# A fused attention and LoRA layer: x(0) loaded first, weights split in another order, first probabilities zeroed on ScalarE

## The chip, the cores and the metric

The kernel runs on the 8 cores of one Trainium2 chip, each with its own quarter of the work; the cores don't talk to each other. The metric is the device time of the slowest core in microseconds.

## The reference

The input x is 32 sequences of 512 rows of 256 numbers, all in float32. An attention layer with a window of 128 keys and a linear layer with gated low-rank parts follow each other, both on the layer-normed input and both added to it:

```python
def _L0_attn_ref(x, wq, wk, wv, wo, q_norm_w, k_norm_w):
    q = (x @ wq.T).reshape(B, T, H, HD)          # 16 heads of 64
    k = (x @ wk.T).reshape(B, T, KV, HD)         # 4 heads of 64
    v = (x @ wv.T).reshape(B, T, KV, HD)
    q = rmsnorm(q, q_norm_w)
    k = rmsnorm(k, k_norm_w)
    ...
    scores = jnp.einsum('bqhd,bkhd->bhqk', q, k) / jnp.sqrt(jnp.float32(HD))
    mask = (i >= j) & (i - j < WIN)
    attn = jax.nn.softmax(jnp.where(mask, scores, -jnp.inf), axis=-1)
    y = jnp.einsum('bhqk,bkhd->bqhd', attn, v).reshape(B, T, H * HD)
    return y @ wo.T

def _L0_ffn_ref(x, weight, gate_w, lora_U, lora_V):
    gate = jax.nn.softmax(xt @ gate_w.T, axis=-1)
    base = xt @ weight.T
    t = jnp.einsum('nh,erh->ner', xt, lora_U)
    lora = jnp.einsum('ne,eor,ner->no', gate, lora_V, t)
    return base + lora / 16

x = x + _L0_attn_ref(_layernorm(x), ...)
x = x + _L0_ffn_ref(_layernorm(x), ...)
```

## The kernel before

Each core takes 4 sequences, as 16 tiles of 128 rows (a tile is T below). A float32 matrix product is made of three fast ones: each operand is split into a high part (a rounded copy, written by ScalarE) and a low part (the rest, subtracted by VectorE), and TensorE adds high x high, low x high and high x low. So each weight goes through four steps once: its load by a DMA from SyncE's queue into w_plain, its high part (high_weights on ScalarE, L363), its low part (low_weights on VectorE, L538; w_o in two halves, low_o_weights, L549; w_v in low_lora_weights, L553), and then its use. The numbers of the weights are 0 and 1 for the first half of Q (one per 128 input columns), 2 for K and V, 3 for the second half of Q, 4 for the linear layer (w_ffn, which is centred first with means from TensorE, L937, and VectorE, L544), 5 for w_o, and 6 for w_v. The text writes w(3) for weight 3 and q(T,n) for half n of the queries of tile T.

Each engine runs one list of instructions in order, written out by hand in a function step(T), which is called for T = 0, 1, 2, ... and works on several tiles at once: at step T the tile T is loaded, centred, transposed and projected, tile T-1 has its keys and queries normed and transposed, tile T-2 has its scores, masks and exponentials, T-3 its probabilities normed and transposed and multiplied with the values, and T-4 to T-7 the output projection and the linear layer. An instruction waits on semaphores for its inputs, and everything behind it on the same engine waits too. The weights are split inside the first steps, by lines such as "if T == 1: low_weights(2)".

Names that the argument needs. On VectorE: x_statistics, x_mean_and_var and centre_x (layer norm of x, L558, L565, L572), low_x (L584), sum_q and sum_k (sums of squares q_ms and k_ms, L616 and L601), mask_and_max (L633, scores of the four groups 1, 2, 3, 0 go to soft with the mask added), inverse (rden, L640). On GpSimd: k_power and q_power (1/sqrt, L275 and L281), norm_q (L288), norm_probs (L312), norm_tails (L305). On ScalarE: high_x (L372), square_k, copy_q, square_q, store_kT (L401), store_qT (L426), exps (L434, each group four pairs of instructions). On TensorE: project_q, project_kv (three matmuls per 128 input columns, L834 to L836), transposes (L840, L888, L897), scores (L879), attend (L912, L920), and keep_busy (L975), matmuls of a constant matrix whose result nobody reads.

Groups 0 and 1 of scores(T) need qT of half 0, groups 2 and 3 that of half 1. The first probabilities' buffer soft[:, 0] and v_skew[:, 0] are zeroed once at the start, by GpSimd. The first norm_tails and the first stores of transposed probabilities write into the space of w_plain, so they wait until all weights are split.

## Time and profile before

| what | us |
|---|---|
| median of 3 runs | 308.07 |
| lowest and highest run | 307.19, 308.09 |
| the profiled execution | 306.73 |
| its span on the slowest core (7) | 304.9 |
| spans of the eight cores | 303.5 to 304.9 |

The span goes from the first to the last instruction of a core; the device time of the same execution is 1.8 us longer. Over the whole span TensorE is busy for 294.2 us (96%), ScalarE 243.8 (80%), GpSimd 211.0 (69%) and VectorE 204.0 (67%). A timeline gives the instructions in order of time, with the idle time of the engine ahead of one and who ended it in brackets.

### The profile page before, as it was taken

What the parts mean: (1) busy time and instruction counts of PE and PEld (TensorE: products, weight loads), DVE (VectorE), ACT (ScalarE), POOL (GpSimd) and SP (SyncE); (2) the same over time, 40 slices, a digit from 0 to 9 for tenths busy, and PEclk for the clock granted to TensorE, in tenths of its full rate; (3) what the DMA queues carried; (4) which work ended last, traced back from release to release, by engine and by line L of the source; (5) the groups of instructions that cost most, each with busy time, mean ns of one, the idle gap of its engine ahead of it and who ended that gap; (6) DMA issues with size and microseconds to landing.
All of it is one profiled execution on the core that took longest, in us unless ns stands there. A gap on an engine that the chain in (4) does not pass through costs nothing.

```text
span 304.9 us, 9199 instructions; the slowest of 8 cores (303.5 to 304.9 us)
## 1 busy us (share of the span) xinstructions
PE 294.2 (96%) x2914; PEld 259.6 (85%) x2914; DVE 204.0 (67%) x979; ACT 243.8 (80%) x840; POOL 211.0 (69%) x254
## 2 busy tenths in 40 slices
PE   6888999999999999999999999999999999999995
PEld 6766778889898989889898988989898988989984
DVE  5798758576765768576665868577567757675555
ACT  3589999888977888787988788788888978879432
POOL 5097999868869676767968676786867676755300
PEclk9999999999999999999999999999999999999999
DMA  6950000100001020200102021000101010000001
GB/s 141 285 161 17 22 3 3 48 7 17 21 3 54 2 69 4 60 11 9 48 2 71 1 83 44 19 19 3 52 3 54 1 44 14 14 24 19 8 11 53
DMA packets 11567, 11.61 MB, mean 38 GB/s; under 512 B 1664, under 2 KB 10752, under 8 KB 11520
## 3 DMA queue, kind: packets, MB, share of 16 engines
q1 hardware_dynamic: 11520, 11.03, 12.5%
q8 instruction: 24, 0.39, 0.5%
q14 instruction: 23, 0.19, 0.2%
HBM read 5.25 MB, written 2.10 MB: 24 GB/s over the span
## 4 chain that ended last, share of the span: by engine, by line
PE 85%; POOL 5%; issue 2%; DMA 2%; DVE 2%; ACT 1%; SPq 1%; POOLq 0%; ACTq 0%
PE ps L834 15%; PE ps L836 13%; PE ps L835 13%; PE ps L879 11%; PE ps L912 10%; PE ps L888 9%; PE ps L840 8%; PE ps L920 3%; PE ps L897 2%; DMA w_plain<-w_qkv 2%; POOL q_r L281 2%; POOL soft L312 1%; POOL q_raw L288 1%; DVE soft L633 1%; POOL k_r L275 1%
## 5 line engine op out<-in xcount | busy, mean ns | idle before, releaser
L434 ACT ACTIVATE soft<-soft,neg_max 128x160 f32<-128x160 f32 (+4 forms) x256 | 102.5, 411 | 9.6 <-DVE neg_max L633 9.6
L312 POOL TENSOR_TENSOR soft<-soft,rden 128x512 f32<-128x512 f32 x64 | 66.6, 1041 | 34.2 <-DVE rden L640 34.2
L633 DVE CUSTOM_DVE_ANT_0 soft<-ps,mask_band 128x160 f32<-128x160 f32 (+4 forms) x256 | 58.5, 300 | 19.0 <-PE ps L879 19.0
L281 POOL TENSOR_TENSOR q_r<-q_ms,minus_half 128x8 f32<-128x8 f32 x32 | 52.8, 1650 | 5.5 <-DVE q_ms L616 5.5
L434 ACT ACTIVATION_READ_ACCUMULATOR soft<-soft,neg_max 128x1 f32 x256 | 50.8, 198 | 0.0
L445 ACT ACTIVATE w_plain<-ps 128x512 f32<-128x512 f32 x64 | 37.6, 595 | 11.3 <-PE ps L888 11.3
L834 PE MATMUL ps<-wqkv_h,xT_h 128*128 128x512 f32 x96 | 40.9, 426 | 1.1 <-DVE xT_l L584 1.1
L888 PE MATMUL ps<-ident,soft 128*128 128x128 f32 x256 | 38.5, 273 | 0.7 <-POOL soft L312 0.7
L879 PE MATMUL ps<-kT,qT 64*128 64x160 f32 (+4 forms) x512 | 38.1, 297 | 0.7 <-ACT kT L401 0.6
L834 PE MATMUL ps<-wo_h,yT_h 128*128 128x256 f32 x128 | 38.7, 303 | 0.0
L836 PE MATMUL ps<-wqkv_l,xT_h 128*128 128x512 f32 x96 | 37.9, 395 | 0.0
L835 PE MATMUL ps<-wqkv_h,xT_l 128*128 128x512 f32 x96 | 37.9, 395 | 0.0
L879 PEld LDWEIGHTS ps<-kT,qT 64*128 64x128 f32 x512 | 34.3, 187 | 3.8 <-issue 3.0
L836 PE MATMUL ps<-wo_l,yT_h 128*128 128x256 f32 x128 | 36.1, 282 | 0.0
L835 PE MATMUL ps<-wo_h,yT_l 128*128 128x256 f32 x128 | 36.0, 281 | 0.0
L288 POOL TENSOR_TENSOR q_raw<-q_raw,q_r 128x512 f32<-128x512 f32 x32 | 33.7, 1054 | 1.4
L616 DVE TENSOR_REDUCE q_ms<-squares 128x8 f32<-128x520 f32 x32 | 21.8, 681 | 18.6 <-ACT squares L409 18.5
L305 POOL TENSOR_TENSOR w_plain<-soft,rden 128x128 f32<-128x128 f32 x64 | 24.8, 398 | 10.6 <-DVE rden L640 10.5
L912 PEld LDWEIGHTS ps<-w_plain,v_skew 128*64 128x64 f32 x512 | 27.6, 137 | 5.2 <-issue 4.8
L888 PEld LDWEIGHTS ps<-ident,soft 128*128 128x128 f32 x256 | 29.9, 140 | 2.5 <-issue 1.5
L912 PE MATMUL ps<-w_plain,v_skew 128*64 128x128 f32 x512 | 31.5, 276 | 0.1
L658 DVE COPY w_plain<-ps 128x512 f32<-128x512 f32 x16 | 11.1, 692 | 25.9 <-PE ps L897 25.9
(101 smaller groups left out, 661.0 us busy)
## 6 DMA issues: line engine op xcount, KB each, us to landing
v_skew<-v_own SPq DMA_DIRECT2D x28, 96.0 KB, 2.1
xs<-x SPq DMA_DIRECT2D x16, 128.0 KB, 2.8
out<-ob SPq DMA_DIRECT2D x16, 128.0 KB, 1.8
w_plain<-w_qkv SPq DMA_DIRECT2D x2, 512.0 KB, 7.7
w_plain<-w_o SPq DMA_DIRECT2D x1, 1024.0 KB, 11.3
v_skew<-v_own SPq DMA_DIRECT2D x28, 32.0 KB, 1.9
w_plain<-w_qkv SPq DMA_DIRECT2D x2, 256.0 KB, 4.2
w_plain<-w_ffn SPq DMA_DIRECT2D x1, 392.0 KB, 8.5
```

Of the source, the lines that this page charges most:

```text
L281: pool.tensor_tensor(q_r[:, T % DEEP, c], q_ms[:, T % DEEP, c], minus_half[:, 0:8], ALU.pow).then_inc(s_qr[n], 1)
L288: pool.tensor_tensor(q, q, q_r[:, T % DEEP, 8 * n:8 * n + 8].unsqueeze(2).to_broadcast([P, 8, HD]), ALU.mult).then_inc(s_qn[n], 1)
L312: pool.tensor_tensor(chunk, chunk, rden[:, T % DEEP, g].unsqueeze(3).to_broadcast([P, 2, 2, P]), ALU.mult).then_inc(s_pn[g], 1)
L434: last = nc.scalar.activation(probs, probs, ACT.Exp, bias=neg_max[:, T % DEEP, g, half, i:i + 1], scale=-1.0, accum_out=den[:, T % DEEP, g ...
L445: nc.scalar.activation(pT[:, T % 2, g].rearrange("p i e q -> p (i e q)"), ps[:, B_PT[g]], ACT.Copy).then_inc(s_ps[g], 1)
L633: last = nc.vector.tensor_tensor_reduce(soft_of(T, g, half)[:, SPAN * i + begin:SPAN * (i + 1)], ps[:, B_S[g][half], 2 * P * i + begin:2 * ...
L834: nc.tensor.matmul(out, stat_h, mov_h, start=first, stop=False, skip_group_check=onto_ended)
L835: nc.tensor.matmul(out, stat_l, mov_h, start=False, stop=False, skip_group_check=onto_ended)
L836: return nc.tensor.matmul(out, stat_h, mov_l, start=False, stop=last, skip_group_check=onto_ended)
L879: last = nc.tensor.matmul(ps[:, B_S[g][half], 2 * P * i + begin:2 * P * i + SPAN], qT[rows, T % 2, p, n], kT[rows, p, keys + begin:keys + ...
L888: last = nc.tensor.transpose(ps[:, B_PT[g], at:at + P], soft_of(T, g, half)[:, QUARTER + P * i:QUARTER + P * (i + 1)], ident[:])
L912: last = nc.tensor.matmul(ps[HD * half:HD * half + HD, B_Y + n, P * p:P * p + P], v_skew[:, T % DEEP, m, cols], pT[:, T % 2, CHUNKS * p + ...
```

## The change

SyncE loads x(0) before all weights; w_v (weight 6), which was loaded first, now comes behind x(1) and ahead of w_ffn. ScalarE zeroes the first probabilities by copying a column of zeros, broadcast, where GpSimd had a memset; GpSimd sets that column. On VectorE the statistics of x(0) and its centring come ahead of the low parts of weights 1 and 0, its low part between them; the low part of weight 2 moves behind sum_q(0,0) and centre_x(1); the first half of w_o moves from the front of step 2 behind the masks of tile 0, and w_v from step 1 to step 2. On ScalarE high_x(0) comes between weights 1 and 0, the squares of q(0,0) ahead of weight 2, w_o behind kT(0), w_ffn behind the second qT of tile 0, and w_v after it. TensorE's keep_busy blocks change from 14 and 9 to 7 and 5, with blocks of 4 and 1 ahead of the second query projection and the K,V projection of tile 0.

```diff
--- before.py
+++ after.py
@@ -106,7 +106,7 @@
 
         ident, bar_later, bar_earlier, share = (sb(n, [P, P]) for n in ("ident", "bar_later", "bar_earlier", "share"))
         mask_band = sb("mask_band", [P, SPAN])
-        minus_half = sb("minus_half", [P, HEADS])
+        minus_half, zero = sb("minus_half", [P, HEADS]), sb("zero", [P, 1])
 
         xs = sb("xs", [P, WIDE, DIM])
@@ -168,6 +168,7 @@
...
         s_kv, s_q = sem("kv_projected"), [sem(f"q{n}_projected") for n in range(2)]
         s_ksq, s_kms, s_kr, s_kn, s_kt, s_kT = (sem(n) for n in ("k_squared", "k_summed", "k_rms_done", "k_normed", "k_transposed", "kT_stored"))
+        s_zeroed_column = sem("zero_column_set")
         s_v, s_zero, s_vs = sem("values_stored"), sem("zeroed"), [sem(f"values_skewed{n}") for n in range(DEEP)]
@@ -242,15 +243,14 @@
...
                 store(T - 12)
                 skew_values(T - 7)
-                if T == 0:
-                    load_weight(6)
+                if T == 1:
                     load_weight(1)
                     load_weight(0)
                     load_norm_weights()
-                if T == 1:
                     load_weight(3)
                     load_weight(2)
                 if T == 2:
+                    load_weight(6)
                     load_weight(4)
                     load_weight(5)
@@ -314,13 +314,11 @@
...
                 pool.memset(v_skew[:, 0], 0.0).then_inc(s_zero, 1)
 
-            def zero_probs():
-                pool.memset(soft[:, 0], 0.0).then_inc(s_zero, 1)
-
             pool.memset(ident[:], 0.0).then_inc(s_const, 1)
             pool.memset(bar_later[:], 0.0).then_inc(s_const, 1)
             pool.memset(bar_earlier[:], 0.0).then_inc(s_const, 1)
             pool.memset(minus_half[:], -0.5).then_inc(s_const, 1)
+            pool.memset(zero[:], 0.0).then_inc(s_zeroed_column, 1)
             pool.memset(share[:], 1.0 / DIM).then_inc(s_const, 1)
             pool.wait_ge(s_const, 5)
@@ -330,7 +328,6 @@
...
                                pattern=[[1, P]], channel_multiplier=-1).then_inc(s_const, 1)
             zero_values()
-            zero_probs()
 
             def step(T):
@@ -362,6 +359,10 @@
...
                 nc.scalar.activation(WEIGHTS[n][1], plain(n), ACT.Copy, scale=1.0 / RANK if n == W_V else 1.0).then_inc(s_wh[n], 1)
 
+            def zero_probs():
+                act.wait_ge(s_zeroed_column, 1)
+                nc.scalar.activation(soft[:, 0], zero[:].unsqueeze(2).unsqueeze(3).to_broadcast([P, GROUPS, 2, 2 * SPAN]), ACT.Copy).then_inc(s_zero, 1)
+
             def high_x(T):
                 if live(T):
@@ -487,33 +488,37 @@
...
                 store_probs(T - 3, 3)
                 if T == 0:
+                    zero_probs()
                     high_weights(1)
+                high_x(T)
+                if T == 0:
                     high_weights(0)
-                    high_weights(6)
                     high_weights(3)
-                high_x(T)
                 store_probs(T - 3, 0)
                 store_probs(T - 3, 2)
                 store_v(T - 1)
-                if T == 1:
-                    high_weights(5)
                 store_qT(T - 1, 0)
                 high_tg(T - 6)
...
                 exps(T - 2, 3)
                 if T == 0:
+                    square_q(T, 0)
                     high_weights(2)
                 copy_q(T, 0)
-                square_q(T, 0)
+                if T > 0:
+                    square_q(T, 0)
                 exps(T - 2, 0)
                 high_y(T - 3, 0)
...
                 store_kT(T - 1)
                 if T == 1:
-                    high_weights(4)
+                    high_weights(5)
                 square_q(T, 1)
                 store_qT(T - 1, 1)
                 store_probs(T - 2, 1)
+                if T == 1:
+                    high_weights(4)
+                    high_weights(6)
 
             def last_tiles():
@@ -748,27 +753,26 @@
...
                 if T == 0:
                     set_masks()
-                    low_weights(1)
-                    norm_weights_product()
-                    low_weights(0)
                 x_statistics(T)
                 add_x1(T - 7)
                 inverse(T - 3, 3)
-                if T == 1:
-                    low_weights(2)
-                if T == 2:
-                    low_o_weights(1)
                 sum_q(T - 1, 0)
                 h_statistics(T - 5)
...
                 x_mean_and_var(T)
                 centre_x(T)
+                if T == 0:
+                    low_weights(1)
+                if T == 1:
+                    low_weights(2)
                 low_y(T - 4, 0)
                 low_y(T - 4, 1)
...
                 mask_and_max(T - 2, 3)
                 mask_and_max(T - 2, 0)
+                if T == 2:
+                    low_o_weights(1)
                 gate_max(T - 6)
                 gate_max_normed(T - 6)
@@ -776,10 +780,13 @@
...
                 inverse(T - 2, 2)
                 gate_inverse(T - 6)
-                if T == 1:
+                if T == 2:
                     low_lora_weights()
                 sum_k(T - 1)
                 low_x(T)
+                if T == 0:
+                    low_weights(0)
+                    norm_weights_product()
                 gate_t(T - 6)
                 store_tails(T - 3)
@@ -1003,9 +1010,11 @@
...
 
             pe.wait_ge(s_const, CONSTANTS)
-            keep_busy(14)
+            keep_busy(7)
 
             def step(T):
+                if T == 1:
+                    keep_busy(4, B_Y)
                 if live(T - 1):
                     freed(pe, (s_htl, T - 6), (s_mm[0], T - 3), (s_qc[1], T - 2))
@@ -1041,6 +1050,8 @@
...
                 if live(T - 1):
                     freed(pe, (s_mm[2], T - 2), (s_yl[1], T - 4), (s_kn, T - 2))
+                    if T == 1:
+                        keep_busy(1, B_Y)
                     project_kv(T - 1)
                 if live(T):
@@ -1073,7 +1084,7 @@
...
                     add_lora(T - 6)
                 if T == 0:
-                    keep_busy(9)
+                    keep_busy(5)
                 if live(T):
                     freed(pe, (s_ps[2], T - 3), (s_mm[0], T - 2), (s_qT[1], T - 2), (s_qsq[0], T - 1))
```

ScalarE's list from the values of tile 0 to the first exponentials, before. L363 is a weight's high part, L426 store_qT, L417 copy_q, L409 square_q, L401 store_kT.

```order
L390 ACTIVATE v_own<-ps,x_rstd 128x256 [waits x_rstd_done,kv_projected]
L363 ACTIVATE wo_h<-w_plain 128x2048 [waits weight5_loaded]
L426 ACTIVATE qT<-ps 128x4x4x32 [waits q0_transposed]
L417 ACTIVATE q_raw<-ps 128x2x4x64 [waits q0_projected]
L409 ACTIVATE squares<-ps 128x2x4x64 [waits q0_projected]
L401 ACTIVATE kT<-ps,qk_w 128x2x128 [waits norm_product_set,k_transposed]
L363 ACTIVATE wffn_h<-w_plain 128x784 [waits ffn_centred]
L409 ACTIVATE squares<-ps 128x2x4x64 [waits q1_projected]
L426 ACTIVATE qT<-ps 128x4x4x32 [waits q1_transposed]
L417 ACTIVATE q_raw<-ps 128x2x4x64 [waits q1_projected]
```

The same stretch with the change (L360 is now the high part, L427, L418, L410, L402 the others).

```order
L427 ACTIVATE qT<-ps 128x4x4x32 [waits q0_transposed]
L418 ACTIVATE q_raw<-ps 128x2x4x64 [waits q0_projected]
L410 ACTIVATE squares<-ps 128x2x4x64 [waits q0_projected]
L402 ACTIVATE kT<-ps,qk_w 128x2x128 [waits norm_product_set,k_transposed]
L360 ACTIVATE wo_h<-w_plain 128x2048 [waits weight5_loaded]
L410 ACTIVATE squares<-ps 128x2x4x64 [waits q1_projected]
L427 ACTIVATE qT<-ps 128x4x4x32 [waits q1_transposed]
L360 ACTIVATE wffn_h<-w_plain 128x784 [waits ffn_centred]
L360 ACTIVATE wv_h<-w_plain 128x256 [waits weight6_loaded]
L418 ACTIVATE q_raw<-ps 128x2x4x64 [waits q1_projected]
```

The copy of w_o with its 2048 columns has moved from ahead of the first qT to behind kT, w_ffn from there to behind the second qT, and w_v has come in after it.

VectorE's list from the low part of weight 3, before. L579 and L558 are the variance of tile 0 and statistics of x(1), L565 and L572 the mean and the centring of x(1), L616 sum_q.

```order
L538 TENSOR_TENSOR wqkv_l<-w_plain,wqkv_h 128x2x512 [waits weight3_high]
L579 TENSOR_SCALAR x_ve<-x_mv 128x1 [waits x_mean_done]
L558 BN_STATS x_stats<-xs 128x6 [waits x_loaded1]
L538 TENSOR_TENSOR wqkv_l<-w_plain,wqkv_h 128x2x512 [waits weight2_high]
L616 TENSOR_REDUCE q_ms<-squares 128x8 [waits x_eps_done,q0_squared]
L565 BN_AGGR x_mv<-x_stats 128x2 [waits x_stats_done]
L572 TENSOR_SCALAR xc<-xs,x_mv 128x256 [waits x_mean_done]
L616 TENSOR_REDUCE q_ms<-squares 128x8 [waits x_eps_done,q1_squared]
```

And with the change (all lines are 5 higher).

```order
L543 TENSOR_TENSOR wqkv_l<-w_plain,wqkv_h 128x2x512 [waits weight3_high]
L584 TENSOR_SCALAR x_ve<-x_mv 128x1 [waits x_mean_done]
L563 BN_STATS x_stats<-xs 128x6 [waits x_loaded1]
L621 TENSOR_REDUCE q_ms<-squares 128x8 [waits x_eps_done,q0_squared]
L570 BN_AGGR x_mv<-x_stats 128x2 [waits x_stats_done]
L577 TENSOR_SCALAR xc<-xs,x_mv 128x256 [waits x_mean_done]
L543 TENSOR_TENSOR wqkv_l<-w_plain,wqkv_h 128x2x512 [waits weight2_high]
L621 TENSOR_REDUCE q_ms<-squares 128x8 [waits x_eps_done,q1_squared]
```

The low part of weight 2 now comes behind sum_q(0,0), the mean and the centring of x(1).

VectorE's list at the end of the masks of tile 0, before. L640 is rden, L601 sum_k, L584 low_x.

```order
L633 ISA soft,neg_max<-ps,mask_band 128x64
L633 ISA neg_max 128x1
L640 RECIPROCAL rden<-den 128x4 [waits group1_exp_done]
L616 TENSOR_REDUCE q_ms<-squares 128x8 [waits x_eps_done,q1_squared]
L640 RECIPROCAL rden<-den 128x4 [waits group2_exp_done]
L601 TENSOR_REDUCE k_ms<-squares 128x4 [waits x_eps_done,k_squared]
L584 TENSOR_TENSOR xT_l<-ps,xT_h 128x256 [waits xT_high]
```

And with the change.

```order
L638 ISA soft,neg_max<-ps,mask_band 128x64
L638 ISA neg_max 128x1
L554 TENSOR_TENSOR wo_l<-w_plain,wo_h 128x1024 [waits weight5_high]
L645 RECIPROCAL rden<-den 128x4 [waits group1_exp_done]
L621 TENSOR_REDUCE q_ms<-squares 128x8 [waits x_eps_done,q1_squared]
L645 RECIPROCAL rden<-den 128x4 [waits group2_exp_done]
L558 SCALAR_TENSOR_TENSOR wv_l<-w_plain,wv_h 128x256 [waits weight6_high]
L606 TENSOR_REDUCE k_ms<-squares 128x4 [waits x_eps_done,k_squared]
L589 TENSOR_TENSOR xT_l<-ps,xT_h 128x256 [waits xT_high]
```

The first half of w_o and the low part of w_v now stand in this stretch.

## Rows read from the trace of the kernel before

**Rows 1.** windows, core 7: stretch, length, busy us (count) per engine, clock, DMA, GB/s
```profile
12.00:14.00 2.00, 2.00 (x9) 1.62 (x10) 2.00 (x4) 1.54 (x2) 0.55 (x1) 1.00 0.96 277
...
28.30:39.30 11.00, 9.66 (x70) 7.54 (x70) 9.39 (x48) 10.62 (x43) 10.91 (x12) 1.00 0.08 25
...
40.00:260.00 220.00, 219.92 (x2246) 195.14 (x2244) 148.05 (x752) 188.37 (x665) 166.66 (x194) 1.00 0.09 27
```

**Rows 2.** spans and clocks of the cores
```profile
core 6: 303.5 us, clock 1.000
...
core 7: 304.9 us, clock 0.999
```

**Rows 3.** timeline of core 6, GpSimd: start us, us, engine, line, operation, [idle <-releaser]
```profile
26.90 1.01 POOL L275 TENSOR_TENSOR k_r<-k_ms,minus_half 128x4 f32<-128x4 f32 x1 [0.64 <-DVE k_ms L601]
```

**Rows 4.** timeline of core 7, GpSimd before and at k_power(1)
```profile
26.56 1.04 POOL L312 TENSOR_TENSOR soft<-soft,rden 128x512 f32<-128x512 f32 x1 [1.06 <-DVE rden L640]
...
28.31 1.01 POOL L275 TENSOR_TENSOR k_r<-k_ms,minus_half 128x4 f32<-128x4 f32 x1 [0.70 <-DVE k_ms L601]
```

**Rows 5.** timeline of core 7, VectorE's first mask copy and GpSimd's memset
```profile
2.58 2.52 DVE L731 COPY mask_band<-bar_later 32x32 f32<-32x32 f32 x1
...
2.84 2.23 POOL L318 MEMSET soft<- 128x2560 f32 x1
```

**Rows 6.** timeline of core 7, ScalarE at w(3), TensorE's first projection
```profile
9.98 1.06 ACT L363 ACTIVATE wqkv_h<-w_plain 128x1024 fp32r<-128x1024 f32 x1 [2.81 <-DMA w_plain<-w_qkv]
...
11.82 0.50 PE L834 MATMUL ps<-wqkv_h,xT_h 128*128 128x512 f32 x1
```

**Rows 7.** load of x(1) (timeline; view of its line), VectorE and TensorE behind it
```profile
4.04 1.45 SPq L216 DMA_DIRECT2D xs<-x  x1
...
DMA to landing us min/median/max: 9.0/9.0/9.0
...
13.02 0.43 DVE L558 BATCH_NORM_STATS2 x_stats<-xs 128x6 f32<-128x256 f32 x1
...
13.36 1.21 DVE L538 TENSOR_TENSOR wqkv_l<-w_plain,wqkv_h 128x1024 fp32r<-128x1024 f32 x1
...
14.64 0.70 DVE L616 TENSOR_REDUCE q_ms<-squares 128x8 f32<-128x520 f32 x1
...
14.72 0.47 PE L834 MATMUL ps<-wqkv_h,xT_h 128*128 128x512 f32 x1
...
15.73 0.69 DVE L616 TENSOR_REDUCE q_ms<-squares 128x8 f32<-128x520 f32 x1
...
15.95 0.39 PE L836 MATMUL ps<-wqkv_l,xT_h 128*128 128x512 f32 x1
```

**Rows 8.** timeline of core 7, ScalarE: w_o's high part, kT, second qT, first exponential
```profile
18.18 1.92 ACT L363 ACTIVATE wo_h<-w_plain 128x2048 fp32r<-128x2048 f32 x1 [0.77 <-DMA w_plain<-w_o]
...
21.43 0.49 ACT L401 ACTIVATE kT<-ps,qk_w 128x256 f32<-128x256 f32 x1
...
23.07 0.60 ACT L426 ACTIVATE qT<-ps 128x512 f32<-128x512 f32 x1
...
24.62 0.38 ACT L434 ACTIVATE soft<-soft,neg_max 128x96 f32<-128x96 f32 x1 [0.47 <-DVE neg_max L633]
```

**Rows 9.** timeline of core 7, VectorE: w_v, w_o, first mask of group 2, k_ms
```profile
16.34 0.42 DVE L553 SCALAR_TENSOR_TENSOR wv_l<-w_plain,wv_h 128x256 fp32r<-128x256 f32 x1
...
20.13 1.23 DVE L549 TENSOR_TENSOR wo_l<-w_plain,wo_h 128x1024 fp32r<-128x1024 f32 x1
...
24.51 0.19 DVE L633 CUSTOM_DVE_ANT_0 soft<-ps,mask_band 128x32 f32<-128x32 f32 x1
...
27.81 0.42 DVE L601 TENSOR_REDUCE k_ms<-squares 128x4 f32<-128x260 f32 x1
```

**Rows 10.** timeline of core 7, TensorE: the two blocks of keep_busy
```profile
2.49 5.83 PE L975 MATMUL ps<-ident 128*128 128x128 f32 x28 [2.49 <-POOL bar_earlier L330]
...
9.63 2.17 PE L975 MATMUL ps<-ident 128*128 128x128 f32 x18
```

## The prediction

> **What bounds the kernel now.** I read the windows first. From 40 to 260 us TensorE is busy for 219.92 of 220 us, so nothing done on another engine there can save time [rows 1]. Before that a different engine rules: between 28.3 and 39.3 us GpSimd is busy for 10.91 of 11.00 us while TensorE has 9.66 [rows 1]. The start is thus a chain that ends in a GpSimd queue without a hole, and the rest is a TensorE queue without a hole. Whatever time the start loses or gains is carried to the end. The cores show that at 1 to 1: core 6 issues its k_power(1) at 26.90 us [rows 3], core 7 at 28.31 us [rows 4], 1.41 us apart; their spans are 303.5 and 304.9 us, 1.4 apart [rows 2]. So I need one number: when does GpSimd get to k_power(1), the last instruction at which it still waits (0.70 us, for k_ms). I call this the gate. The wait before it, 1.06 us for rden of group 1, belongs to the same chain [rows 4].
>
> **What does get earlier.** *Masks.* VectorE's first mask copies take 2.52 us, to 5.10 us, which is when GpSimd's memset of soft (2.84 + 2.23) ends [rows 5]. The change puts that zeroing on ScalarE, where it lies in the wait for the first weight. GpSimd's v_skew memset of 512 columns stays, a fifth of the 2560 columns, so 0.5 us of this hold remain and the masks end some 2.1 us sooner. The Trainium skill (GPSIMD Engine Reference, Specifications) says that GpSimd shares SBUF interfaces with VectorE and contends with VectorE's two-port and two-input instructions; by that rule the hold goes with the memset, and the trace agrees (both end at 5.1 us).
>
> *x(0).* It is loaded first and split ahead of everything; low_x(0) no longer stands behind w(3), whose high part starts on landing, at 9.98 us [rows 6]. The first projection, now at 11.82 us [rows 6], can go near 8.2. But the second needs w(3), and K,V need w(2) and their low parts. These 3.6 us end in a wait for DMA: worth nothing at the gate by themselves. The second projection may gain about 1.2 us (low part right behind the high part), also not the last thing.
>
> **K,V of tile 0: a little later.** In both kernels VectorE's low part of w(2) stands behind the statistics of x(1), and x(1) lands at 4.04 + 9.0 = 13.0 us, just when they start (13.02) [rows 7]. After them the low part started in 0.34 us (13.36) [rows 7]. Now sum_q(0,0), the mean and centre_x(1) come between; in the trace these three take 1.09 us (14.64 to 15.73) [rows 7]. Against that, the 128 KB of w_v now queue behind x(1): at 277 GB/s [rows 1] that is 0.47 us. Net 1.09 - 0.47 = +0.6 us: K,V at 15.3 rather than 14.72 us [rows 7]. Bounds: if x(1) comes no sooner, +1.1; if it lands with w(2), the floor is w(2)'s landing (11.5) plus 1.06 high and 1.21 low (parts of this size, [rows 6, 7]), so 13.9, or -0.8.
>
> From there to kT(0) the trace has slack that takes this up. Now the split of w_o (18.18, 1.92 us) stands ahead of store_qT(0,0), copy and squares of q(1,0), and kT comes at 21.43 [rows 8]. Taking it away frees ScalarE, but these instructions now wait for TensorE, whose project_q(1,0) hangs behind K,V, x(1) and the mean of w_ffn. With K,V 0.6 later I get kT(0) at 21.5, unchanged.
>
> **ScalarE from kT(0) to the exponentials: the loss.** At this point the change puts w_o's high part, 1.8 us net of overlap (1.92 in [rows 8]), between store_kT(0) and square_q(1,1). Queued behind it are square_q(1,1), then store_qT(0,1), which TensorE needs for scores of groups 2, 3 and 0, then w_ffn and now also w_v (0.3), copy_q and exps(0,1). In the trace store_qT(0,1) starts at 23.07 and exps(0,1) at 24.62 after 0.47 us of idling [rows 8]. Now store_qT(0,1): w_ffn's part, which stood between, makes way for w_o's: 784 columns for 2048, an estimate of 0.7 us (1.92 x 784 / 2048) for 1.8, so 23.07 + 1.1 = 24.2, done 24.8. Exps(0,1): 24.62 + 1.8 + 0.3 - 0.5 of idling = 26.2, or +1.6. GpSimd is ready earlier with q(0,1), which helps nobody: TensorE stops after group 1's scores.
>
> **VectorE behind the scores.** Group 2's masking began at 24.51 [rows 9]; scores of group 2 cannot start before 24.8, so masking starts near 25.55, +1.04, and the groups behind it follow without a hole. Behind the last of them came rden of group 1, on which GpSimd started at 26.56 [rows 4]. There the change puts low_o_weights(1), 1.23 us, and low_lora_weights, 0.42 us, ahead of k_ms. Before, the first was done at 20.13 and the second at 16.34 [rows 9], in time that cost nothing at the gate. Adding up: 26.56 + 1.04 + 1.23 = 28.8 for rden of group 1; sum_q(1,1) 0.6 and the second reciprocal 0.15; w_v 0.4, so 29.95; k_ms 0.4 (it started at 27.81) [rows 9]; gate at 30.35 us. Against 28.31 that is **+2.0 us**. The exponentials alone would give +1.6, so ScalarE and VectorE both are late and the larger counts. Behind the gate the order on GpSimd is as before, and its VectorE inputs have over 1 us in hand, so nothing is won back by 40 us.
>
> **Sum.** Profiled execution: span 304.9 + 2.0 = 306.9, with the 1.8 us around the span (306.73 - 304.9) 308.7. Against the median of the runs, 308.07 + 2.0 = **310.1 us**. The bounds of the K,V term move it by -1.4 (floor) and +0.5, hence 308.7 to 310.6. The zeroing on ScalarE (an activation of 2560 columns; 1.92 us were 2048, so an estimate of 2.4) has the wait for the first weight part as cover; should that cover be gone, the wait for w(3), whose high part starts at 9.98 [rows 6], still hides it.
>
> **Rivals.** (1) *Landings hide most of it; no change within 0.3%* (0.9 us, about what a measurement of this kernel can tell). The order of DMAs changes and x(1) might land beside w(2). For it: core 6 is 1.4 us ahead of core 7 in the same run. Against: the slowest of eight counts, and the bytes ahead of x(1) fall by 128 KB only. It gives the floor above, 308.7. Chance 0.20.
> (2) *The head start passes; faster.* VectorE's sum_q(0,0) goes from 14.64 [rows 7] to about 12.9 since it is no longer behind the low part of w(2), and GpSimd's normalisation of q chains from it. If the path to the gate is this one, all 1.7 us pass: 306.4. It decides only if ScalarE has some 2.2 us in hand between kT(0) and exps(0,1); [rows 8] show 0.47. It would need an instruction there that waits anyway, which I don't see. Chance 0.10.
> (3) *TensorE at its lower level.* The blocks of keep_busy are cut from 14 and 9 to 7 and 5, with 4 and 1 later. The first 28 matmuls of the warm-up took 5.83 us (0.21 each) and after a wait 18 took 2.17 (0.12) [rows 10]: the first at 1.2 GHz in part, the latter at 2.4, while the granted clock reads 1.00 [rows 1]. If the waits for w(3) and x(1) keep the engine at 1.2 GHz through K,V of tile 0 (14.72 to 16.34 [rows 7]), its 1.6 us nearly double: 1.4 more, 311.5. The Trainium skill (TensorE: Matmul & The Clock Gate, What's actually happening) says that the clock follows how busy the engine has recently been, and so bears on this. Against: before, the engine waited 1.3 us (8.32 to 9.63) and was at 2.4 GHz after it [rows 10]. Chance 0.08.
>
> **How the numbers follow.** Forecast 310.1 with 0.62, rival 1 0.20, rival 2 0.10, rival 3 0.08. Slower by over 0.3% (above 309.0) has the forecast and rival 3: 0.70; same 0.20; faster 0.10. The range leaves out rival 2 and half of rival 3; it takes in the floor with the spread of the runs before (307.19 to 308.09) under it, and +0.5 with as much above: 307.6 to 311.3.
>
> **What would show it.** In the changed kernel's profile: the first projection near 8.2 us and then TensorE waiting; K,V at 15.3 us (13.9 to 15.8); on ScalarE the 2048-column split of w_o right behind kT(0), with store_qT(0,1) after 24 us; TensorE idle over 1 us between scores of group 1 and 2; the 1024-column subtraction between the last mask and rden; the gate at 30.35 us; 40 to 260 us as full as before. I am wrong if the gate is before 28.3 us, or if it is later and the end isn't, which would mean that TensorE's full queue after 40 us has room.

## The result, and the profile after

| what | before | after |
|---|---|---|
| median of the runs, us (22 each) | 307.40 | 308.31 |
| lowest and highest, us | 306.71, 309.49 | 307.64, 308.76 |
| mean span of all cores (before: the runs beside b_column; after: its 22), us | 304.36 | 305.73 |
| the profiled execution, us | 306.73 | 308.12 |
| its span on the slowest core, us | 304.9 (core 7) | 306.3 (core 0) |

The ratio is 1.0025 with a 95% interval of 1.0015 to 1.0036: slower by 0.8 us (0.0025 of 307.40; the medians in the table are 0.9 apart), in the range, but less than half of the +2.0 us of the forecast. Now and then the cores of one die run at a lower granted clock and a run takes 325 to 348 us; such runs are left out of every ratio, mean span and count of cores below. The sign came from the place that was named; the size did not. All rows below are of core 0 of the changed kernel unless said otherwise.

First the start: a timeline (start us, us, engine, line, operation, and in brackets the idle time and its releaser), of TensorE, VectorE and ScalarE.

```profile
8.12 0.47 PE L841 MATMUL ps<-wqkv_h,xT_h 128*128 128x512 f32 x1
...
14.31 0.47 PE L841 MATMUL ps<-wqkv_h,xT_h 128*128 128x512 f32 x1 [0.75 <-DVE wqkv_l L543]
```

```profile
3.90 0.43 DVE L563 BATCH_NORM_STATS2 x_stats<-xs 128x6 f32<-128x256 f32 x1
...
11.55 0.42 DVE L563 BATCH_NORM_STATS2 x_stats<-xs 128x6 f32<-128x256 f32 x1
11.88 0.68 DVE L621 TENSOR_REDUCE q_ms<-squares 128x8 f32<-128x520 f32 x1
12.47 0.17 DVE L570 BATCH_NORM_AGGREGATE x_mv<-x_stats 128x2 f32<-128x6 f32 x1
12.68 0.35 DVE L577 TENSOR_SCALAR xc<-xs,x_mv 128x256 f32<-128x256 f32 x1
12.95 1.22 DVE L543 TENSOR_TENSOR wqkv_l<-w_plain,wqkv_h 128x1024 fp32r<-128x1024 f32 x1
```

The first projection is 3.7 us earlier than in [rows 6]. The statistics of x(1) start at 11.55 us with no wait of their own, against 13.02 in [rows 7]. The load of x(1) is issued at 3.58 us and lands 7.8 us later, at 11.4, where it was issued at 4.04 and took 9.0 [rows 7]: it has come 1.6 us sooner, not 0.47 (timeline of SyncE, view of that line):

```profile
3.58 0.47 SPq L217 DMA_DIRECT2D xs<-x  x1
...
DMA to landing us min/median/max: 7.8/7.8/7.8
```

K,V start at 14.31 instead of 14.72 us.

Now ScalarE behind the keys and queries of tile 0, the rows that answer to [rows 8], and what TensorE does meanwhile.

```profile
20.35 0.48 ACT L402 ACTIVATE kT<-ps,qk_w 128x256 f32<-128x256 f32 x1
20.70 1.92 ACT L360 ACTIVATE wo_h<-w_plain 128x2048 fp32r<-128x2048 f32 x1
22.51 0.61 ACT L410 ACTIVATE squares<-ps 128x512 f32<-128x512 f32 x1
22.98 0.62 ACT L427 ACTIVATE qT<-ps 128x512 f32<-128x512 f32 x1
23.46 0.89 ACT L360 ACTIVATE wffn_h<-w_plain 128x784 fp32r<-128x784 f32 x1
24.20 0.44 ACT L360 ACTIVATE wv_h<-w_plain 128x256 fp32r<-128x256 f32 x1
24.51 0.62 ACT L418 ACTIVATE q_raw<-ps 128x512 f32<-128x512 f32 x1
24.99 0.41 ACT L435 ACTIVATE soft<-soft,neg_max 128x96 f32<-128x96 f32 x1
```

```profile
21.36 0.72 PE L886 MATMUL ps<-kT,qT 64*128 64x96 f32 x8
23.75 1.16 PE L886 MATMUL ps<-kT,qT 64*128 64x32 f32 x16 [1.67 <-ACT qT L427]
25.23 1.12 PE L886 MATMUL ps<-kT,qT 64*128 64x32 f32 x8 [0.33 <-issue]
26.29 0.79 PE L841 MATMUL ps<-wqkv_h,xT_h 128*128 128x512 f32 x1
26.88 0.63 PE L842 MATMUL ps<-wqkv_h,xT_l 128*128 128x512 f32 x1
```

w_o's high part stands between kT and the second qT, and TensorE waits 1.67 us for that qT. After it a product of 512 columns takes 0.63 us where it took 0.39 [rows 7]. The windows (stretch, length, busy us of TensorE, its weight loads, VectorE, ScalarE and GpSimd, granted clock, DMA share, GB/s) show why: the granted clock is 0.50 from 25 to 31.5 us. That is TensorE's lower level, 1.2 instead of 2.4 GHz, called half level below.

```profile
20.00:25.00 5.00, 3.24 (x33) 2.37 (x31) 2.56 (x20) 5.00 (x9) 3.86 (x4) 0.99 0.13 35
25.00:31.50 6.50, 6.09 (x22) 4.86 (x23) 5.88 (x26) 4.96 (x24) 2.37 (x3) 0.50 0.01 4
...
40.00:260.00 220.00, 219.79 (x2248) 194.52 (x2247) 148.28 (x752) 188.74 (x666) 168.18 (x197) 1.00 0.09 27
```

VectorE and GpSimd up to the gate, which answer to [rows 9] and [rows 4]:

```profile
24.44 0.19 DVE L638 CUSTOM_DVE_ANT_0 soft<-ps,mask_band 128x32 f32<-128x32 f32 x1 [1.45 <-PE ps L886]
...
26.91 1.22 DVE L554 TENSOR_TENSOR wo_l<-w_plain,wo_h 128x1024 fp32r<-128x1024 f32 x1
28.05 0.17 DVE L645 RECIPROCAL rden<-den 128x4 f32<-128x4 f32 x1
...
28.80 0.82 DVE L558 SCALAR_TENSOR_TENSOR wv_l<-w_plain,wv_h 128x256 fp32r<-128x256 f32 x1
29.67 0.42 DVE L606 TENSOR_REDUCE k_ms<-squares 128x4 f32<-128x260 f32 x1
```

```profile
28.30 1.04 POOL L312 TENSOR_TENSOR soft<-soft,rden 128x512 f32<-128x512 f32 x1 [4.25 <-DVE rden L645]
30.17 1.01 POOL L275 TENSOR_TENSOR k_r<-k_ms,minus_half 128x4 f32<-128x4 f32 x1 [0.83 <-DVE k_ms L606]
```

The gate is at 30.17 us, 1.9 us later than in [rows 4]; the forecast was 30.35. Over the eight cores it stands at 28.8 to 30.2 us (mean 29.65), where it was at 26.9 to 28.3 (mean 27.69). So the start loses what was predicted, and the span grows by only 1.4 us between the two profiled executions. The missing part must be behind the gate, in the queue of TensorE that is full in both (219.79 us of 220 here, 219.92 in [rows 1]).

The lines view of TensorE from 60 to 240 us, shapes kept apart (line, operation, count | busy us, mean ns | idle us), has it. Before, core 0:

```profile
L834 PE MATMUL ps<-wo_h,yT_h 128*128 128x256 f32 x80 | 24.2, 302 | 0.0
L836 PE MATMUL ps<-wo_l,yT_h 128*128 128x256 f32 x80 | 22.6, 283 | 0.0
L835 PE MATMUL ps<-wo_h,yT_l 128*128 128x256 f32 x80 | 22.5, 281 | 0.0
```

And the changed kernel:

```profile
L841 PE MATMUL ps<-wo_h,yT_h 128*128 128x256 f32 x80 | 24.1, 301 | 0.0
L843 PE MATMUL ps<-wo_l,yT_h 128*128 128x256 f32 x80 | 22.3, 279 | 0.0
L842 PE MATMUL ps<-wo_h,yT_l 128*128 128x256 f32 x80 | 22.3, 279 | 0.0
```

Of the large groups only the products of w_o differ, by 0.6 us in ten tiles. From the first attend of the second tile to that of the thirteenth the kernel before takes 190.54 us on every core (190.54 to 190.56), the changed one 190.04 (190.03 to 190.06): 11 equal tiles with the same instructions in the same order.

### The profile page after: what moved, and what is told of

Same layout as the page of the kernel before. It is cut to its first block, busy times and chain, and to the rows that moved or that the text cites. A ratio compares the mean times of both kernels' runs of the same rounds, so it can differ in the third digit from the quotient of the medians.

```text
span 306.3 us, 9176 instructions; the slowest of 8 cores (304.7 to 306.3 us)
## 1 busy us (share of the span) xinstructions
PE 295.2 (96%) x2902; PEld 260.1 (85%) x2902; DVE 202.0 (66%) x979; ACT 245.8 (80%) x841; POOL 208.6 (68%) x254
## 4 chain that ended last, share of the span: by engine, by line
PE 88%; ACT 4%; DVE 3%; DMA 2%; issue 2%; SPq 1%; ACTq 0%
PE ps L841 16%; PE ps L843 14%; PE ps L842 14%; PE ps L886 12%; PE ps L919 10%; PE ps L895 9%; PE ps L847 8%; PE ps L927 3%; PE ps L904 2%; DMA w_plain<-w_qkv 2%; ACT soft L435 1%; DVE wqkv_l L543 1%; ACT wo_h L360 1%; ACT squares L410 1%; PE ps L944 0%
## 5 line engine op out<-in xcount | busy, mean ns | idle before, releaser
L841 PE MATMUL ps<-wqkv_h,xT_h 128*128 128x512 f32 x96 | 41.7, 434 | 2.0 <-DVE wqkv_l L543 1.8
L886 PE MATMUL ps<-kT,qT 64*128 64x160 f32 (+4 forms) x512 | 39.0, 300 | 2.9 <-ACT qT L427 1.7
L842 PE MATMUL ps<-wqkv_h,xT_l 128*128 128x512 f32 x96 | 38.6, 402 | 0.0
L919 PE MATMUL ps<-w_plain,v_skew 128*64 128x128 f32 x512 | 31.5, 276 | 0.0
L418 ACT ACTIVATE q_raw<-ps 128x512 f32<-128x512 f32 x32 | 19.5, 609 | 10.9 <-PE ps L843 10.9
```

What stands on the lines that cost most here:

```text
L841: nc.tensor.matmul(out, stat_h, mov_h, start=first, stop=False, skip_group_check=onto_ended)
L842: nc.tensor.matmul(out, stat_l, mov_h, start=False, stop=False, skip_group_check=onto_ended)
L886: last = nc.tensor.matmul(ps[:, B_S[g][half], 2 * P * i + begin:2 * P * i + SPAN], qT[rows, T % 2, p, n], kT[rows, p, keys + begin:keys + ...
L919: last = nc.tensor.matmul(ps[HD * half:HD * half + HD, B_Y + n, P * p:P * p + P], v_skew[:, T % DEEP, m, cols], pT[:, T % 2, CHUNKS * p + ...
```

## The experiments

Two questions: why is the steady part faster, and what in the start makes the loss? A sensitive measure beside the median is the mean span of all cores over all runs of a kernel, since the slowest of eight varies by itself; the mean span of a kernel is known to some 0.05 us (standard error over its runs; 0.12 for best).

### The steady part

The theory: the new 4-byte column zero is allocated ahead of xs and of all tiles behind it and shifts them; where a tile starts matters to w_o's products. The rival: the new order of the start changes the phase between the engines for the whole run.

**b_column**, the kernel before with the column and nothing else:

```diff
-        minus_half = sb("minus_half", [P, HEADS])
+        minus_half, spare = sb("minus_half", [P, HEADS]), sb("spare", [P, 1])
```

> The kernel before with one more SBUF column of 4 bytes per partition at the place where the change puts the column of zeros; nothing reads or writes it, no instruction differs. Theory A (address): in the change's profile the w_o matmuls of the steady part follow each other more quickly than before, and 11 tiles take 190.0 us instead of 190.5; the 4-byte shift of all later tiles does that. Then this kernel has the same gate as before (k_power(1) 26.9 to 28.3 us by core), 11 tiles from the second to the thirteenth attention in 190.0 us, and is faster by about 0.7 us, ratio 0.998. Theory B (order of the instructions or their place in memory): 190.5 us and ratio 1.000.

**a_column_last**, the changed kernel with its column behind all other tiles:

```diff
-        minus_half, zero = sb("minus_half", [P, HEADS]), sb("zero", [P, 1])
+        minus_half = sb("minus_half", [P, HEADS])
         ...
         ob = sb("ob", [P, 2, DIM])
+        zero = sb("zero", [P, 1])
```

> The changed kernel with the column of zeros allocated behind all other tiles, so that every tile stands where it stood before. Theory A (address): the 11 tiles take 190.5 us again and the kernel is 0.7 us slower than the changed one, 1.0050 against before. Theory B: 190.0 us and no difference from the changed kernel, 1.0025.

Measured: b_column 306.08 us, ratio to the kernel before 0.9959 (0.9939 to 0.9978), eleven tiles 190.04 us; a_column_last 308.96 us, 1.0050 (1.0034 to 1.0065), 190.55 us. A column that nobody reads makes the kernel before faster; moving it makes the changed one slower. The rival has fallen. In mean spans the column is worth 304.36 - 303.57 = 0.8 us in the one and 306.43 - 305.73 = 0.7 us in the other.

**b_column_yT** moves only yT_h and yT_l by 4 bytes (what follows moves by 16), **b_column3** uses 12 bytes instead of 4:

```diff
+        spare = sb("spare", [P, 1])
         yT_h, yT_l = (sb(n, [P, 2, YC, P], F32R) for n in ("yT_h", "yT_l"))
+        spare2 = sb("spare2", [P, 3])
```

```diff
-        minus_half = sb("minus_half", [P, HEADS])
+        minus_half, spare = sb("minus_half", [P, HEADS]), sb("spare", [P, 3])
```

> The kernel before with the unused column of 4 bytes put directly ahead of yT_h, and 12 more bytes behind yT_l, so that only yT_h and yT_l move by 4 bytes and what follows moves by 16. The column of 4 bytes ahead of nearly all tiles gave 0.9959 of before, with 190.04 us for eleven tiles instead of 190.54, and in the change's trace it is the w_o matmuls, 24 per tile, that follow each other more quickly (120.5 ns to 117.2 for wo_l, yT_h). Theory A1: it is where the stationary operand yT stands that counts (its load is not hidden under 256 columns). Then this kernel has 190.04 to 190.15 us and a ratio near 0.996. Theory A2: another tile's place (soft, xT, hT, qT) is what counts: 190.5 us, ratio 1.000.

> The kernel before with three unused columns (12 bytes) where the change has one. All later tiles move by 12 bytes instead of 4: the tiles that stood at 12 modulo 16 (by adding the sizes of the tiles ahead) now stand at 8 modulo 16, where one column put them at 0. If a start at a multiple of 16 is needed, 11 tiles take 190.5 us and the ratio is 1.000. If a multiple of 8 is enough, 190.04 us and 0.996.

Measured: b_column_yT 306.45 us, 0.9964 (0.9946 to 0.9982), eleven tiles 190.06 to 190.17; b_column3 306.32 us, 0.9971 (0.9955 to 0.9988), 190.03 to 190.07. Moving yT alone brings 0.4 to 0.5 of the 0.5 us, and yT is the operand that the products of w_o hold stationary, 24 products of 256 columns in a tile. Added up from the sizes allocated ahead of it, yT starts 12 bytes past a multiple of 16 before, 0 with 4 bytes more and 8 with 12 more: both of the latter are fast. 4 bytes past a multiple of 16 was not tried. Not every stationary operand shows it: by the same sums xT starts 12 bytes past a multiple of 16 before too, and its products of 512 columns take 423, 395 and 395 ns before and 422, 394 and 395 after. The Trainium skill (SBUF — State Buffer, Operand start alignment) asks for a multiple of the element size, 4 here, and says that this is about legality and not speed; all these kernels keep it, and their eleven tiles differ by 0.5 us. Why the products of w_o are slower at 12 bytes past is not shown.

### The start

**a_split_back**: the changed kernel with w_o, w_ffn and w_v split at the old places (w_v's high part, which is loaded later now, just ahead of w_o's). x(0) first, the small blocks of keep_busy and the zeroing on ScalarE stay.

```diff
                 store_v(T - 1)
+                if T == 1:
+                    high_weights(6)
+                    high_weights(5)
                 store_qT(T - 1, 0)
...
                 if T == 1:
-                    high_weights(5)
+                    high_weights(4)
                 square_q(T, 1)
                 store_qT(T - 1, 1)
                 store_probs(T - 2, 1)
-                if T == 1:
-                    high_weights(4)
-                    high_weights(6)
...
                 inverse(T - 3, 3)
+                if T == 2:
+                    low_o_weights(1)
                 sum_q(T - 1, 0)
...
                 mask_and_max(T - 2, 0)
-                if T == 2:
-                    low_o_weights(1)
...
-                if T == 2:
+                if T == 1:
                     low_lora_weights()
```

> The changed kernel with the split of w_o, w_v and w_ffn back at its places of before on ScalarE and VectorE (w_v just ahead of w_o on ScalarE, since it is loaded later); loads, zeroing, x(0) first and keep_busy stay changed. My theory: the loss at the start is this displaced split. Then there is no wait for the second qT between the scores of groups 1 and 2, the gate (k_power(1)) goes from 28.8 to 30.2 us by core to about 27 to 28, and the time from 1.0025 to about 0.996 of before. Rival (the loads' order or the K,V projection behind x(1) costs the time): the gate stays near 30 us and the ratio near 1.0025.

Measured: 306.07 us, 0.9952 (0.9932 to 0.9971), and on another chip (a_split_back_again, below) 306.35 us, 0.9963 (0.9946 to 0.9979). The timeline of core 0, GpSimd, has the wait for rden and the gate where they were before, 1.06 and 0.69 us of waiting:

```profile
25.86 1.04 POOL L312 TENSOR_TENSOR soft<-soft,rden 128x512 f32<-128x512 f32 x1 [1.06 <-DVE rden L645]
27.59 1.01 POOL L275 TENSOR_TENSOR k_r<-k_ms,minus_half 128x4 f32<-128x4 f32 x1 [0.69 <-DVE k_ms L606]
```

Its mean span, 303.75 us, is that of b_column (303.57) and no less: with the splits at these places, loading x(0) first and all that goes with it is worth nothing at the end, and the whole loss lies in the later splits.

**a_act_back2** takes back ScalarE's part alone (w_v behind copy_q(0,1), w_o ahead of store_qT(0,0), w_ffn behind kT(0)) and leaves VectorE's.

> The changed kernel with ScalarE's splits alone moved back: w_v behind copy_q(0,1), w_o ahead of store_qT(0,0), w_ffn behind kT(0). VectorE keeps w_o's first half behind the last mask and w_v ahead of k_ms. By the theory that both queues are late, ScalarE's loss is gone here and VectorE's stays: masks of group 2 begin at 24.5 as in the kernel before, rden of group 1 comes 1.2 us later than there, and the gate is near 28.3 + 1.2 + 0.4 - 0.6 of waiting in between = 29.3 us; TensorE does not wait ahead of group 2's scores, so no half level; the median 306.08 (both parts back) + 1.0 = 307.1 us, ratio 0.998 to 1.000. The rival: VectorE's two subtractions fall into its waits, the gate is as with all splits back (27.6 to 28.5), and the ratio is 0.995.

Measured: 307.87 us, 1.0005 (0.9981 to 1.0030), mean span 304.71, 1.0 us over a_split_back. That is what VectorE's part alone costs, with the half level that it brings. Core 1, the slowest, has the forecast's chain; its masks end at 26.59 and then come w_o, the reciprocals, w_v:

```profile
26.59 1.22 DVE L555 TENSOR_TENSOR wo_l<-w_plain,wo_h 128x1024 fp32r<-128x1024 f32 x1
27.72 0.17 DVE L646 RECIPROCAL rden<-den 128x4 f32<-128x4 f32 x1
...
28.48 0.82 DVE L559 SCALAR_TENSOR_TENSOR wv_l<-w_plain,wv_h 128x256 fp32r<-128x256 f32 x1
29.22 0.41 DVE L607 TENSOR_REDUCE k_ms<-squares 128x4 f32<-128x260 f32 x1
```

I had expected that nothing would bring half level back here. 53 of 96 cores show it nevertheless (their mean clock is 0.994). The profile has a wait ahead of it: low_x(2) stands behind the two subtractions, and TensorE waits for it ahead of project_q(2,0) for 2.2 us on all eight cores, where it waited 0.7 to 1.1 in the kernel before. Core 1:

```profile
30.11 0.47 PE L842 MATMUL ps<-wqkv_h,xT_h 128*128 128x512 f32 x1 [2.21 <-DVE xT_l L590]
```

On core 0 the clock of the stretch behind this wait, 28 to 30 us, is 0.61; on cores 3, 4 and 7 it stays at 1.00 behind the same wait. The 43 cores without half level have a mean span of 304.26, only 0.5 us over a_split_back. They are chosen by how they ran, so this is a hint and not a measurement: VectorE's late splits may cost 0.5 us by themselves, and the rest by the clock.

**a_fill** and **a_hold** give TensorE something to do in its waits, matmuls that nobody reads; a_hold has both blocks, a_fill the first.

```diff
                     scores(T - 2, 1)
+                if T == 2:
+                    keep_busy(6, 3)
...
+                    if T == 2:
+                        keep_busy(8)
                     project_q(T, 0)
```

> The changed kernel with a keep_busy(6) on TensorE between the scores of group 1 and group 2 of tile 0, where it waits 1.7 us for the second qT and where, on core 0, its clock is at the lower of the two levels from about 25 to 31 us. If that lower level costs time at the gate, the clock stays at the upper level, the scores of groups 3 and 0 and K,V of tile 1 run at full pace, the gate is 0.4 to 0.7 us earlier and the time 0.3 to 0.6 us below the changed kernel's (1.001 of before). Rival: the clock level costs nothing since ScalarE and VectorE are late anyway: gate and time as changed, 1.0025.

> The changed kernel with two blocks of matmuls that nobody reads: 6 ahead of the scores of group 2 of tile 0 (bank 3), 8 ahead of project_q(2,0), where TensorE still waited 1 us or more with the first block alone, and after which half level stood on some cores. If the half level between 25 and 35 us costs what the spans of cores with and without it differ by (0.7 us of the slowest core), then no core shows it and the median is 307.6 us, ratio 1.000. If it is a mere companion of late scores and costs nothing, the ratio stays at 1.0025 (308.3 us). If the added matmuls themselves stand in the way, it is above 1.003. The matmuls of w_o keep their pace of 190.0 us for eleven tiles by either.

Measured: a_fill 308.15 us, 1.0027 (1.0009 to 1.0044), mean span 305.33; a_hold 307.76 us, 1.0023 (1.0002 to 1.0044), 305.25. Cores with a mean clock below 0.9975, which is a stretch at half level in the start: 162 of 176 in the changed kernel, 30 of 88 with one block, 2 of 96 with both. The waits bring half level. They don't decide it alone: with the first block alone it is gone at 25 us but returns on some cores after the next wait (project_q(2,0), 1.82 us for xT_l), while others have the same 1.82 us and keep the upper level. Two windows each of a_fill, core 2 and then core 0:

```profile
25.00:28.00 3.00, 2.55 (x18) 1.93 (x16) 2.89 (x17) 3.00 (x17) 0.76 (x1) 1.00 0.00 0
30.00:34.00 4.00, 4.00 (x14) 2.90 (x13) 3.36 (x11) 2.83 (x13) 3.92 (x5) 0.61 0.20 57
```

```profile
25.00:28.00 3.00, 2.90 (x20) 2.27 (x20) 2.89 (x17) 3.00 (x18) 0.40 (x1) 1.00 0.00 0
30.00:34.00 4.00, 3.64 (x19) 2.55 (x18) 3.41 (x10) 3.09 (x15) 3.92 (x5) 1.00 0.20 57
```

Keeping the clock is worth 305.73 - 305.25 = 0.5 us of mean span, less what the blocks themselves cost; in the ratios nothing of it can be told (1.0023 against 1.0025, where 1.000 was expected). It is not worth 2 us: core 6 of a_hold has its clock at 1.00 and still its gate at 30.41 us, because VectorE's queue ends as late. It starts w_o's part at 27.29 us, rden comes at 28.43, and w_v's low part takes 0.82 us beside norm_probs as in the changed kernel:

```profile
28.68 1.04 POOL L312 TENSOR_TENSOR soft<-soft,rden 128x512 f32<-128x512 f32 x1 [3.80 <-DVE rden L645]
...
30.41 1.01 POOL L275 TENSOR_TENSOR k_r<-k_ms,minus_half 128x4 f32<-128x4 f32 x1 [0.69 <-DVE k_ms L606]
```

**a_dve_later** puts VectorE's two splits one step further, behind k_ms and low_x(2):

```diff
                 mask_and_max(T - 2, 0)
-                if T == 2:
-                    low_o_weights(1)
...
-                if T == 2:
-                    low_lora_weights()
                 sum_k(T - 1)
                 low_x(T)
+                if T == 2:
+                    low_lora_weights()
+                    low_o_weights(1)
```

> The changed kernel with only VectorE's two late parts moved: w_v and the first half of w_o come behind sum_k(1) and low_x(2) instead of ahead of them. ScalarE's order stays. My working had ScalarE alone at +1.6 us and both at +2.0. So the gate comes 0.4 us or more earlier (on core 0 of the changed kernel k_ms waited for k's squares until 29.67, so there it gains nothing), att 0 0.2 to 0.5 us earlier, time 1.001 of before. Rival (VectorE's 1.65 us are what counts): gate 1.5 us earlier, 0.9975.

Measured: 309.22 us, 1.0053 (1.0035 to 1.0071), mean span 306.35: a miss, and the instructive one. rden comes earlier (norm_probs at 26.75 on core 0), but with TensorE at half level k_ms then waits 1.59 us for the squares of k, and the subtractions now run beside GpSimd behind the gate, with w_ffn's pushed behind them:

```profile
30.74 2.33 POOL L281 TENSOR_TENSOR q_r<-q_ms,minus_half 128x8 f32<-128x8 f32 x1
33.15 1.77 POOL L288 TENSOR_TENSOR q_raw<-q_raw,q_r 128x512 f32<-128x512 f32 x1
```

```profile
30.36 2.36 DVE L554 TENSOR_TENSOR wo_l<-w_plain,wo_h 128x1024 fp32r<-128x1024 f32 x2
...
33.06 0.96 DVE L543 TENSOR_TENSOR wffn_l<-w_plain,wffn_h 128x784 fp32r<-128x784 f32 x1
```

GpSimd's two took 1.90 and 1.04 us at this place in b_column (core 7), where w_ffn's subtraction ran beside the first of them. The Trainium skill (GPSIMD Engine Reference, Specifications) names the contention of GpSimd with VectorE instructions that have two inputs in SBUF; w_plain - w_h is one, and the trace agrees with 0.82 for 0.42 us (w_v), 2.33 for 1.90 and 1.77 for 1.04. VectorE's own subtractions of w_o and w_ffn keep their 1.2 and 0.96 us here.

### Candidates

**best**: a_act_back2's places on ScalarE, and on VectorE w_o's first half ahead of sum_q(1,0), w_v behind low_x(1). **best2_fill** and **best2_hold**: w_o behind store_qT(0,0) instead, with one or two blocks of matmuls. **best_hold**: best with three blocks (5, 4 and 8). a_split_back_again repeats a_split_back.

> The changed kernel with the split of w_o and w_ffn back at its places of before, as in a_split_back, but w_v's high part ahead of k's squares on ScalarE (it waited there behind the values until 17.0 us) and its low part on VectorE behind sum_k(0) and low_x(1) instead of ahead. In a_split_back k_r(0) started at 17.6 to 18.4 us because k_ms stood behind w_v's low part; here k_r(0) at 16.0 to 17.3 as in the changed kernel. If the head start then passes, the gate is 26.3 to 27.4 us, about 1 us before that of the kernel before, and the ratio 0.9925 (0.9959 for the column and 1.0 us). Rival: something else is late at the same time (ScalarE's w_o, which waits for its landing at 17 to 18 us): gate 27.3 to 28.3 and 0.9955.

> A candidate. The changed kernel with ScalarE's split of w_o behind store_qT(0,0) rather than ahead of it (so that its landing at 18.6 us is not waited for), w_ffn behind kT(0), w_v behind copy_q(0,1); on VectorE w_o's first half ahead of sum_q(1,0), w_v behind low_x(1); and 4 matmuls that nobody reads ahead of the scores of group 2 against the half level. If the wait for w_o's landing was what held the earlier candidate on its slower cores, the gates are at 26.4 to 27.5 us and the median 305.5 us, ratio 0.993. If w_o's place does not matter, it is that of the splits moved back, 0.995. If w_o behind qT makes kT(0) late by its 1.9 us, the ratio is 0.999 or more.

> The same candidate with 8 more matmuls that nobody reads, ahead of project_q(2,0). If half level returns there on some cores with 4 matmuls alone, this one is faster by 0.3 to 0.7 us in the median, 0.992; if not, the two are the same.

> The first candidate (ScalarE: w_v behind copy_q(0,1), w_o ahead of store_qT(0,0), w_ffn behind kT(0); VectorE: w_o's first half ahead of sum_q(1,0), w_v behind low_x(1)) with three blocks of matmuls that nobody reads at step 2: 5 ahead of the transposes of q(0,1), 4 ahead of the scores of group 2, 8 ahead of project_q(2,0). Its cores without half level had spans of 303.0 us in the mean and 304.2 at most, those with it 306.1. If half level follows TensorE's waits, hardly a core shows it now and the median is 305.7 us, below the 306.1 us of the changed kernel with its splits moved back. If it comes from something else, some cores keep it in half of the executions and the median stays at 307.5 us. If the blocks cost as much as they save, spans without half level are 303.8 us and the median 306.4 us.

> The changed kernel with all three splits moved back, as run before (306.07 us, ratio 0.9952), beside the candidate on one chip: the same again, 306.1 us within 0.3 us. If the candidate is better, it is so here by 0.1 per cent or more.

The four candidates all came out slower than expected (ratios of 0.9925, 0.993, 0.992 and 305.7 us had been forecast):

| kernel | median us | ratio (95%) | mean span | cores at half level |
|---|---|---|---|---|
| best | 307.50 | 0.9989 (0.9963 to 1.0015) | 303.5 | 16 of 88 |
| best2_fill | 306.95 | 0.9983 (0.9953 to 1.0012) | 303.7 | 3 of 80 |
| best2_hold | 306.57 | 0.9977 (0.9955 to 0.9999) | 304.1 | 2 of 96 |
| best_hold | 307.51 | 1.0006 (0.9991 to 1.0020) | 304.67 | 0 of 96 |
| a_split_back_again | 306.35 | 0.9963 (0.9946 to 0.9979) | 303.76 | 0 of 96 |

The cores of best without half level are the earliest of all, 302.97 us, 0.8 us below a_split_back: here a part of the head start does seem to pass. But the runs in which two or three cores fall to half level read 307.5 to 308.6 and the others 305.6 to 306.0: the slowest core decides. best_hold removes half level altogether, but its cores are at 304.67, 1.7 us over best's undisturbed ones: the blocks cost more than the clock. The one of 8 ahead of project_q(2,0) is what best2_hold has over best2_fill, and there it costs 304.1 - 303.7 = 0.4 us of mean span; the other two were not tried apart. On best's slower cores w_o is waited for, here core 2:

```profile
18.63 1.92 ACT L360 ACTIVATE wo_h<-w_plain 128x2048 fp32r<-128x2048 f32 x1 [1.46 <-DMA w_plain<-w_o]
```

The lowest ratio of all is a_split_back's, equal to b_column's within the intervals: the splits stay where they were, and the column stays.

## Why the prediction was right in the start and wrong in the size

| kernel | mean span us | step |
|---|---|---|
| before | 304.36 | |
| b_column | 303.57 | -0.8, tiles shifted by 4 bytes |
| a_split_back | 303.75 | +0.2, all that comes first |
| a_act_back2 | 304.71 | +1.0, VectorE's splits late, half level on 53 of 96 cores |
| a_hold | 305.25 | +0.5, ScalarE's splits late too, clock kept by two blocks |
| after | 305.73 | +0.5, half level on 162 of 176 cores |

- **The failed step** is in "the rest is a TensorE queue without a hole. Whatever time the start loses or gains is carried to the end". The queue is full in both kernels, but a full queue has a length, and I took it as fixed. Its w_o products became faster, since the diff's second line, the column zero, moved yT: a term of -0.8 us that my sum lacked. I read that line as a declaration and costed it at nothing. The start's loss, 305.73 - 303.57 = 2.2 us, or 306.43 - 304.36 = 2.1 with the column out of the way, is the forecast's +2.0, and the gate's mean over the cores moved by 29.65 - 27.69 = 2.0.
- **Why the medians differ by 0.9 and the means by 1.4.** Before, the slowest core lies 1.0 us over the mean, after 0.75. This part is seen, not explained.
- **The gate**, forecast at 30.35 us, came at 30.17. That it came so near is partly luck: inside it terms missed and cancelled. K,V at 14.31 instead of 15.3 and kT at 20.35 instead of 21.5: the term for x(1)'s landing was mis-sized (0.47 forecast, 1.6 measured), which is the mechanism of rival 1. So the second qT came at 22.98 (24.2), group 2's masks at 24.44 (25.55) and exps(0,1) at 24.99 (26.2); before, the last two were at 24.51 [rows 9] and 24.62 [rows 8]. So the forecast's +1.04 for the masks of group 2 was nothing on this core, and its +1.6 for exps(0,1) was 0.4. In their place stand half level, at which the masks of the last three groups take from 24.44 to 26.91 us with a wait for the scores of 0.57 in them (before, from 24.51 to 26.31), and which delays K,V of tile 1 and with it k's squares; and w_v's low part at 0.82 instead of 0.42 us beside GpSimd. The +1.23 for w_o's first half is as forecast.
- **ScalarE's share** was forecast as +1.6, nearly as large as VectorE's +2.0. Alone VectorE's costs 1.0, a part of it by the clock; with ScalarE's on top it is 1.0 more, at least half of it by the clock as far as a_hold tells. ScalarE's alone was not run. That both queues are late is right; that the larger alone counts is not what the runs show. One path on which they meet is TensorE's wait for qT and the clock after it.
- **Rival 3** (half level, chance 0.08) did occur, on nearly every core, but not at K,V of tile 0, where the small blocks of keep_busy held (14.31 us, products of 0.47): it follows the 1.67 us that TensorE waits for qT, a wait that the forecast itself had ("idle over 1 us between scores of group 1 and 2"). I priced the wait for the engines behind it and not for the clock; its price was some 0.5 us and not the 1.4 of the rival. What the rival says of the warm-up with [rows 1] isn't in them: those rows are of 12 to 14 us, and the block ran from 2.49 to 8.32.
- **Rival 1** was right on the landing and wrong on the result: the head start of 0.4 us at K,V and 1.1 at kT did not reach the gate. **Rival 2** fell: in a_split_back the head start passes nothing, and only the cores of best without half level show 0.6 to 0.8 us of it. **Zeroing on ScalarE**: 2.33 us, estimate 2.4, hidden as said; VectorE's first mask copy took 0.36 us where it took 2.52 [rows 5], and the masks ended 2.1 us sooner, as forecast.

## What to carry to other kernels

Where a kernel is one long full queue, look at what the change does to every instruction in it, allocation included: a 4-byte tile ahead of a matmul's stationary operand moved the whole run by 0.8 us, as much as a rearrangement of the start, and such a shift should be tried by itself before any other edit is judged. Splitting work "later" is free only up to the first engine that another waits for, and here two late queues cost more than the one that was run alone. Price a wait of TensorE in the start twice: for those behind it, and for the clock after it.

## What the runs showed that I had not expected

- The stationary operand yT of the fp32r products of 256 columns at 12 bytes past a multiple of 16: 283 and 281 ns for 279 in the lines view, 190.54 for 190.04 us in eleven tiles; at 0 and 8 bytes past it is fast alike.
- After a wait of 1.67 us at 22 us of the run, the granted clock stood at 0.50 for 6.5 us, 512 columns in 0.63 instead of 0.39 us; blocks of matmuls in the waits took it from 162 of 176 cores to 2 of 96, and that was worth 0.5 us of mean span. Where such blocks stood in the way, they cost more (best_hold).
- b_column_yT shows half level in the start too, on core 5, while TensorE is busy: at 10 to 14 us, after a wait of 1.98 us ahead of the transposes of x(0).

```profile
10.00:14.00 4.00, 4.00 (x22) 3.96 (x21) 2.58 (x6) 2.38 (x3) 0.55 (x1) 0.59 1.04 348
```
